# State-space block: chunks prepared all at once or inside the scan loop

**Profiler page.** One profiled execution on the slowest core, in us unless ns is written; L12 is line 12 of the kernel. 1 busy time (PEld: TensorE's weight loads), 2 busy tenths in 40 slices (PEclk: granted clock), 3 DMA queues, 4 the chain that ended last, 5 costly groups with the idle time before them and its releaser, 6 DMA issues. The chain is left out here.

```text
span 973.4 us, 12307 instructions
## 1 busy us (share of the span) xinstructions
PE 771.3 (79%) x4172; PEld 492.2 (51%) x4172; DVE 631.1 (65%) x1186; ACT 351.2 (36%) x619; POOL 567.0 (58%) x481
## 2 busy tenths in 40 slices
PE   5688899467459999899581993989898985699993
PEld 3244455243159998799481331323232322458992
DVE  5588788689923332232167569999999987642335
ACT  4356577323113332233100365444434420122323
POOL 3886622333356777777654006999999961461333
PEclk9689999879869999999895986999999998599997
DMA  2968496090026877774181140443554100375923
GB/s 67 192 141 181 103 234 276 10 350 1 22 49 251 248 258 229 250 262 155 54 324 36 36 126 6 102 108 108 108 108 108 64 2 0 136 272 189 304 89 87
DMA packets 68738, 137.46 MB, mean 141 GB/s; under 512 B 13063, under 2 KB 40877, under 8 KB 66500
## 3 DMA queue, kind: packets, MB, share of 16 engines
q1 hardware_dynamic: 58468, 123.12, 42.0%
q0 software_dynamic: 7616, 13.21, 5.6%
q10 hardware_dynamic: 2592, 0.34, 0.2%
HBM read 111.23 MB, written 27.83 MB: 143 GB/s over the span
## 5 line engine op out<-in xcount | busy, mean ns | idle before, releaser
L1576 POOL TENSOR_TENSOR m_dbu<-m_du,m_bs 128x1024 f32<-128x1024 f32 x64 | 148.7, 2348 | 2.6 <-DVE m_h L1760 2.6
L1920 PE MATMUL m_acc<-m_hc,identity 128*128 128x512 f32 x256 | 127.8, 623 | 25.2 <-DVE m_hc L1771 25.0
L1760 DVE TENSOR_TENSOR_SCAN m_h<-m_da,m_dbu 128x1024 f32<-128x1024 f32 x64 | 144.2, 2272 | 0.4 <-ACT m_da L1650 0.4
L1192 DVE TENSOR_TENSOR e_a<-e_px,e_silu 128x480 f32<-128x480 f32 x64 | 42.1, 658 | 138.9 <-ACT e_silu L1145 138.9
L1650 ACT ACTIVATE m_da<-m_delta,m_nega 128x510 f32<-128x510 f32 x128 | 83.0, 680 | 109.7 <-DVE m_h L1760 109.7
L1081 POOL DMA_INDIRECT e_g<-expert_rows,row_table x80 | 76.8, 960 | 41.5 <-issue 23.5
L484 DVE TENSOR_REDUCE a_mx<-a_s 128x2 f32<-128x512 f32 x128 | 84.3, 688 | 24.2 <-PE a_s L595 22.0
L1920 PEld LDWEIGHTS m_acc<-m_hc,identity 128*128 128x128 f32 x256 | 44.2, 191 | 105.4 <-DVE m_hc L1771 57.8
L1096 POOL DMA_INDIRECT pick_results<-e_out,row_table x80 | 79.3, 991 | 26.9 <-issue 23.4
L434 ACT ACTIVATE a_pt<-a_s 128x512 f32<-128x512 f32 x128 | 73.2, 598 | 40.6 <-PE a_s L608 39.0
L1145 ACT ACTIVATE e_silu<-e_px 128x480 f32<-128x480 f32 x64 | 36.5, 570 | 110.4 <-PE e_px L1292 110.4
(11 more groups left out here) (346 smaller groups left out, 1423.3 us busy)
## 6 DMA issues: line engine op xcount, KB each, us to landing
w<-in_w1T_dram SPq DMA_DIRECT2D x16, 1536.0 KB, 12.6
s_w<-in_wts_dram SPq DMA_DIRECT2D x22, 768.0 KB, 5.1
m_bs<-state_inputs SPq DMA_DIRECT2D x16, 1024.0 KB, 8.1
w<-in_w2T_dram SPq DMA_DIRECT2D x16, 768.0 KB, 14.1
pick_results<-a_zero SPq DMA_DIRECT2D x16, 512.0 KB, 10.0
e_z<-pick_results SPq DMA_DIRECT2D x16, 512.0 KB, 10.7
a_bounce<-a_part SPq DMA_DIRECT2D x8, 768.0 KB, 5.0
m_cs<-state_inputs SPq DMA_DIRECT2D x16, 256.0 KB, 3.3
```

The source lines that it names most:

```text
L1576: pool.tensor_tensor(dBu[m % SRING][:], du[:, :, c * CH:(c + 1) * CH], row, ALU.mult).then_inc(dBu_ready, 1)
L1760: v.tensor_tensor_scan(hst[m % SRING][:].rearrange("p h t -> p (h t)"), dA[m % 2][:].rearrange("p h b t -> p (h b t)"), dBu[m % SRING][:]. ...
L1920: x = pe.matmul(acc[h][:], ident[:], hC[m % HRING][:, h, :], start=False, stop=(n == DS - 1))
```

**Timings so far.**

| what | value |
|---|---|
| time, median of three runs | 980.12 us |
| the profiled execution: time / span in the trace | 975.41 us / 973.4 us |
| busy over the span: PE, DVE, ACT, POOL | 79%, 65%, 36%, 58% |
| scans (`m_h`), DVE | 64, 2272 ns each, 0.4 us idle before them in all |
| read-outs (`m_hc`), DVE | 48, 1189 ns each |
| adding states up (`m_acc`), PE | 256 instructions, 127.8 us busy |
| `m_dbu`, POOL | 64, 2348 ns each |

**Task.**

```python
def _mamba(h, ...):
    xz = h @ in_proj_w
    u, z = jnp.split(xz, 2, axis=-1)
    u = jax.nn.silu(_causal_dwconv(u, conv_w, conv_b))
    x_dbl = u @ x_proj_w
    dt, Bm, Cm = jnp.split(x_dbl, [DT_RANK, DT_RANK + D_STATE], axis=-1)
    delta = jax.nn.softplus(dt @ dt_w + dt_b)
    A = -jnp.exp(A_log)
    dA = jnp.exp(jnp.einsum('bld,dn->bldn', delta, A))
    dBu = jnp.einsum('bld,bln,bld->bldn', delta, Bm, u)
    # scan over tokens: h = dA * h + dBu ; y = sum_n h * C
    ...
    y = ys.transpose(1, 0, 2) + u * D
    y = y * jax.nn.silu(z)
    return y @ out_proj_w
# around it: layernorm, h + (h @ sq_w + sq_b), y * (y @ srw_w + srw_b), residual, layernorm
```

**Modification.** Before the loop only chunk 0 is prepared up to its `delta`, and chunk 1 up to its convolution. The rest of the preparation and each finished chunk's output projection and second gate are issued between the units of the loop. They share one PSUM bank, `side`; the C row has one bank, where it had two. `delta`, `du` and the B/C rows hold two chunks instead of four; `lost` and `logs` of the softplus lie in SBUF. GpSimd takes 19 of the 64 read-outs, where it took 16. The first norm for the residual is made by ScalarE inside the loop. Weights are waited for one by one.

```diff
-BRING = 3
+BRING, CRING = 3, 2
-SHARE = 4
+POOLED = [(2, 5, 8, 11, 14)] * (NCH - 1) + [(2, 6, 10, 13)]
...
-        pC = [psum(f"pc{i}", [P, CH]) for i in range(2)]
+        pC, side = psum("pc", [P, CH]), psum("side", [P, CH])
...
-        lost = [x[:].rearrange("p h b t -> p h (b t)") for x in dA]
+        SIDE = bank[3]
...
 # gpsimd, in the loop
+                if n == 14 and c + 1 < NCH:
+                    delta_u(c + 1)
...
 # scalar, in the loop, behind the two exponentials of the unit
+                more = c + 1 < NCH
+                if n == 1 and more:
+                    u_part(c + 1, SIDE)
+                if n in (2, 3, 13, 14):
+                    act.wait_ge(centre_ready, 1)
+                    first_norm(c * TPC + (2, 3, 13, 14).index(n))
+                if n == 4 and c:
+                    out_part(c - 1, SIDE)
+                if n == 5 and more:
+                    rows_part(c + 1, SIDE)
+                if n == 6 and more:
+                    act.wait_ge(dBu_ready, DS * c)
+                    size(c + 1, 0, SIDE)
+                    raw(c + 1, 0, SIDE)
+                if n == 7 and more:
+                    size(c + 1, 1, SIDE)
+                    raw(c + 1, 1, SIDE)
+                if n == 8:
+                    z_part(c, 0)
+                    if more:
+                        e_part(c + 1)
+                if n == 9 and more:
+                    ln_part(c + 1)
+                if n == 10:
+                    z_part(c, 1)
+                if n == 12:
+                    z_gate(c)
+            out_part(NCH - 1, bank[4])
...
 # vector, in the loop, behind advance(m + 1), read_out(m) and gated(c - 1)
+                if c + 1 < NCH:
+                    if n == 7:
+                        lose(c + 1)
+                    if n == 8:
+                        keep(c + 1)
+                    if n == 9:
+                        add_logs(c + 1)
+                    if n == 10:
+                        finish(c + 1)
+                if c and n == 8:
+                    gate(c - 1, SIDE)
+                if c + 2 < NCH and n == 11:
+                    convolve(c + 2, DC - 1, SIDE)
+                    for k in range(DC - 1):
+                        convolve(c + 2, k, SIDE)
...
 # tensor: the C row, and in the loop behind add(m, c, n)
             def broadcast(m, c, n):
-                j = dve_unit(m)
-                if j > 1:
-                    pe.wait_ge(hC_ready, j - 1)
-                pe.matmul(pC[j % 2][:], ident[0:BCR, DS + n:DS + n + 1].to_broadcast([BCR, P]),
+                j = dve_units(m)
+                if j:
+                    pe.wait_ge(hC_ready, j)
+                else:
+                    pe.wait_ge(conv_ready, 2)
+                pe.matmul(pC[:], ident[0:BCR, DS + n:DS + n + 1].to_broadcast([BCR, P]), rowsBC[:, c % 2],
...
+                if n == 0 and c:
+                    if more:
+                        pe.wait_ge(u_ready, DH * (c + 2))
+                    project(c - 1, SIDE)
+                if n == 1 and more:
+                    if c:
+                        pe.wait_ge(out_ready, c)
+                    dbc(c + 1, SIDE)
+                if n == 2 and more:
+                    pe.wait_ge(dt_ready, c + 2)
+                    dl(c + 1, 0, SIDE)
+                if n == 3 and more:
+                    pe.wait_ge(raw_ready, DH * (c + 1) + 1)
+                    dl(c + 1, 1, SIDE)
+                if n == 4:
...
+                    z(c, 0, SIDE)
+                if n == 6:
...
+                    z(c, 1, SIDE)
+                if n == 7 and c:
...
+                    through_srw(c - 1, SIDE)
+                if n == 9 and c + 2 < NCH:
+                    pe.wait_ge(z_read, DH * (c + 1))
...
+                    u_second(c + 2, SIDE)
+                if n == 12 and c + 2 < NCH:
+                    pe.wait_ge(conv_ready, c + 3)
+                    u_first(c + 2, SIDE, (0, 1))
+                if n == 13 and c + 2 < NCH:
+                    u_first(c + 2, SIDE, (2, 3))
+                if n == 9 and not more:
...
+                    turn_back(0, SIDE)
```

More of the change, by code:

```diff
@@ L1415, in mamba @@
         hC = [sb(f"hc{i}", [P, DH, CH]) for i in range(HRING)]
-        logs = (hC[0][:], hC[1][:], gT[:, 0:DH], gT[:, DH:2 * DH])
         acc = [psum(f"acc{h}", [P, CH]) for h in range(DH)]
-        pC = [psum(f"pc{i}", [P, CH]) for i in range(2)]
+        pC, side = psum("pc", [P, CH]), psum("side", [P, CH])
         dA = [psum(f"da{i}", [P, DH, 2, S]) for i in range(2)]
-        bank = ([x[:] for x in (*acc, *pC)]
+        bank = ([x[:] for x in (*acc, pC, side)]
                 + [x[:, h].rearrange("p b t -> p (b t)") for x in dA for h in range(DH)])
-        lost = [x[:].rearrange("p h b t -> p h (b t)") for x in dA]
+        SIDE = bank[3]
         vecs = {"g": 0, "b": 1, "sq_b": 2, "srw_b": 3, "scale": 4, "conv_b": 6, "dt_b": 8, "D": 10}
@@ L1459, in units, with pool_units, dve_units @@
                 yield m, m // DS, m % DS
-        ZE = DH * NCH // 2
-        z_bank = [1, 4, 5, 6, 0, 1, 2, 3]
         def on_pool(m):
-            return m % SHARE == SHARE - 1
-        def dve_unit(m):
-            return m - m // SHARE
+            return m % DS in POOLED[m // DS]
+        def pool_units(m):
+            return sum(on_pool(k) for k in range(m))
+        def dve_units(m):
+            return m - pool_units(m)
         def wait_read_out(eng, m):
             if on_pool(m):
-                eng.wait_ge(pool_hC_ready, m // SHARE + 1)
+                eng.wait_ge(pool_hC_ready, pool_units(m) + 1)
@@ L1475, in wait_read_out, with tokens @@
             else:
[L1476 to L1486, removed]
+                eng.wait_ge(hC_ready, dve_units(m) + 1)
+        def tokens(c):
+            return slice(c * CH, (c + 1) * CH)
+        pooled = [m for m in range(UN) if on_pool(m)]
@@ L1507, in spread_b, with spread_c @@
                     sp.wait_ge(dBu_ready, BG * (p - BRING + 1))
[L1508 to L1519, removed]
-                spread_b(p)
[L1521 to L1528, removed]
+                sp.dma_start(Bs[p % BRING][:], brows[c, g * BG:(g + 1) * BG, :].unsqueeze(0).to_broadcast([P, BG, CH])
+                             ).then_inc(b_loaded[p % BRING], 16)
+            def spread_c(k):
+                c, n = pooled[k] // DS, pooled[k] % DS
+                sp.wait_ge(rows_out[c], 16)
+                if k >= CRING:
+                    sp.wait_ge(pool_hC_ready, k - CRING + 1)
+                sp.dma_start(Cs[k % CRING][:], brows[c, DS + n:DS + n + 1, :].to_broadcast([P, CH])
+                             ).then_inc(c_loaded[k % CRING], 16)
+            spread_b(0)
+            spread_b(1)
+            spread_c(0)
+            spread_c(1)
+            for p in range(2, UN // BG):
+                spread_b(p)
+                for k in range(2, len(pooled)):
+                    if pooled[k - 2] // BG == p - 2:
+                        spread_c(k)
         @block.gpsimd
@@ L1543, in _ @@
             norms.roots(pool, step, 0)
+            pool.wait_ge(norms.rstd_ready, NCH)
+            step.then(pool.tensor_tensor(centre[:], norms.mean_var[:, 0, :, 0], norms.rstd[:, 0, :], ALU.mult))
+            pool.tensor_scalar(centre[:], centre[:], -1.0, 1.0, ALU.mult, ALU.mult).then_inc(centre_ready, 1)
             pool.wait_ge(vec_loaded, 16 * NVEC)
@@ L1584, in _ @@
         def _(act):
[L1585 to L1588, removed]
+            for n in ("g", "b", "sq_b"):
+                act.dma_start(col(n), io["m_" + n].unsqueeze(1)).then_inc(ln_loaded, 16)
             for n in ("conv_b", "dt_b", "D"):
@@ L1613, in dl @@
[L1613 to L1618, removed]
-            over_chunks(u, dt, dl)
-            act.wait_ge(dl_read, DH * NCH)
-            for c in range(NCH):
-                at = slice(c * CH, (c + 1) * CH)
-                act.activation(du[:, :, at], du[:, :, at], ACT.Exp, scale=-1.0).then_inc(e_ready, 1)
@@ L1636, in _, with u_part @@
-            act.wait_ge(z_read, ZE)
-            for c in range(NCH // 2):
-                at = slice(c * CH, (c + 1) * CH)
-                act.activation(SZ[:, :, at], SZ[:, :, at], ACT.Silu).then_inc(z_ready, DH)
+            def u_part(c, first):
+                act.wait_ge(first_psum, c + 1)
+                act.activation(U[:, 0, tokens(c)], first, ACT.Silu, bias=col("conv_b", 0)).then_inc(u_ready, 1)
+                act.wait_ge(conv_ready, c + 1)
+                act.activation(U[:, 1, tokens(c)], U[:, 1, tokens(c)], ACT.Silu).then_inc(u_ready, 1)
@@ new lines, in z_part, with z_gate, rows_part @@
+            def z_part(c, h):
+                act.wait_ge(z_psum, DH * c + h + 1)
+                act.activation(SZ[:, h, tokens(c)], SIDE, ACT.Copy).then_inc(z_read, 1)
+            def z_gate(c):
+                act.wait_ge(z_read, DH * (c + 1))
+                act.activation(SZ[:, :, tokens(c)], SZ[:, :, tokens(c)], ACT.Silu).then_inc(z_ready, 1)
+            def rows_part(c, x):
```

(241 more changed lines are left out.)

262 lines of the change are left out of this document (79 added, 183 removed).

**Effect.** Change in run time: +0.53%.

The changed kernel takes 984.24 us (median of 20 runs, 980.05 to 987.53), the kernel before in the same series 979.12 us: a ratio of 1.0053, 95% interval 1.0035 to 1.0072. It is slower by about 5 us.

What follows compares the result with a forecast made beforehand. The prediction took VectorE to limit the loop, with TensorE near full. Minus 45 us ahead of the loop, plus 20 VectorE work, plus 10 waits and table loads, minus 7 behind gave minus 22: 958 us, between 942 and 976.

Steps and rivals of the forecast that it cites:

- plus 30: Scan loop: plus 20 us of work added on VectorE and plus 10 us for waits and table loads.
- The first scan comes 45 us earlier: Ahead of the loop: the first scan moves from 601.7 to 557 us, a gain of 45 us.
- What moves onto VectorE in the loop is paid in full: In the loop VectorE is busy 197.3 of 198 us, so work moved onto it there costs its whole time.
- VectorE's added work is 20 us: In the loop: softplus 15 us, two convolutions 6, three gates 2, less three read-outs 3.5; sum plus 20 us.
- 12 passes of 1.23 us: In the loop: softplus of three chunks on VectorE, 12 passes at 1.23 us each, 15 us.
- 5 us of waits for TensorE: In the loop: TensorE, busy 176 of 198 us, receives about 40 us; with one C bank, 5 us of waits.
- One C bank leaves little slack: In the loop: VectorE and TensorE near full and a single C bank, part of the reason for 5 us of waits.
- 5 us for table loads on ScalarE: In the loop: about six table loads of 1.28 us per chunk exceed the slack of two dA buffers, 5 us.
- The tail shortens by 7 us: Behind the loop: last gating to last residual falls from 24 us to about 17, a gain of 7 us.
- The strongest way to the other side: In the loop: one side bank couples TensorE and ScalarE, 64 us of stalls, about 1012 us; slower by over 1%: 0.06.

**Why the prediction was wrong.**

It forecast 958 us (942 to 976), a gain of 22 us; the kernel took 984.24 us against 979.12, a loss of 5. The main cause: the scan loop became 58.0 us longer (202.7 to 260.7 us), where plus 30 had been forecast, and that used up what was gained around it, 43.3 us ahead and 8.3 us behind. Half of the 58.0 us is more work on VectorE, 30.1 us, half is VectorE idle, 27.9 us, nearly all of it (26.9 us) waiting for the C row that TensorE had not yet written. The forecast had 20 us for the first half and 10 us for the second.

- **The first scan comes 45 us earlier.** Right: 43.3 us, from 77.9 to 34.6 us after the start of the block.
- **What moves onto VectorE in the loop is paid in full.** Right for the most part: with three softplus passes of chunks 1 to 3 left out, 16.9 us of work, the loop was 15.9 us shorter in the profiled execution, but the timed runs gained 1.07%, 10.5 us (ratios to before 0.9946 and 1.0053).
- **VectorE's added work is 20 us.** Mis-sized: 30.1 us. The step that failed is "12 passes of 1.23 us": they took 1.96, 1.19, 2.47 and 2.48 us, 24.3 us in all and not 14.8. The row of 1.23 us was read where GpSimd was idle and one operand lay in PSUM. In the loop GpSimd is busy 204 of 261 us, both operands lie in SBUF, and two-input passes that began during a GpSimd product ended 1.1 us after that product did. The same passes over SBUF took 1.23 us ahead of the loop, while GpSimd stood still.
- **5 us of waits for TensorE.** This is the step that failed most. 42 us of TensorE work were added (the sum of its groups that write the side bank), as forecast (about 40), but it was taken as an average against 198 us of loop. TensorE works in order, and the added jobs crowd at the turn from chunk to chunk, ahead of the C rows. With their matmuls narrowed to 32 or 64 of 512 columns and all else alike, the waits fell from 26.9 to 8.9 us, and the kernel took 966.11 us in place of 984. With the taps (matmuls) of the next convolution merely put ahead of a C row, into 6 us in which TensorE idled, it took 971.80 us, 0.9954 of the kernel before (0.9925 to 0.9983): this order alone decided between a small gain and a small loss.
- **"One C bank leaves little slack."** Right only together with the load. The kernel before with one C bank took 979.47 us against 978.01. The kernel before with the added work put into its loop as copies that nobody waits for had 14.6 us of waits and took 1027.18 us with two banks, 21.5 us and 1035.83 us with one (loops of 253.2 and 260.4 us).
- **5 us for table loads on ScalarE.** None that the trace shows: no scan was preceded by idle time, though 20 table loads of 1.28 us stand in the loop. ScalarE is busy 141 of 261 us and takes them in the time in which it would wait for a scan.
- **The tail shortens by 7 us.** Right: 8.3 us.
- **The strongest way to the other side** named TensorE and ScalarE holding each other through the side bank, 1 us a unit and 1012 us in all. That the kernel would be slower was right, the mechanism was not: all of TensorE's idle time in the loop was ended by VectorE and none by ScalarE, and copies of the added work that use no side bank gave 21.5 us of waits, where the changed kernel has 26.9, in a loop of 260.4 us (against 260.7, with 4.6 us more work on VectorE, so that the equal length is in part luck). The other 5.4 us of waits are not explained.

TensorE's lower clock is part of the waits. The granted clock of the loop fell from 0.98 to 0.90, and behind four of TensorE's idle stretches a C row took 2.04 to 2.07 us; behind the others it took 1.12 us, once 1.49. An estimate from rows: ahead of the waits of 4.2 and 5.4 us TensorE's instructions took 2.7 and 3.9 us longer than the same ones at the full clock, and the wait of 5.6 us in chunk 0 is 3.1 us longer than those at the same place in chunks 1 and 2 (2.48 us each), together about 10 of the 26.9 us. The lower clock alone does not make the waits: with the side jobs narrowed the granted clock was 0.89, C rows of 2.07 us were there as well, and 8.9 us of waits were left. The run with the taps put early changed the order and the clock together, so the two are not separated further.

**What to carry to other kernels.**

Moving preparation into a loop pays only what the loop's engines have free at the place where it lands: add the jobs up between two results that the limiting engine needs, not over the whole loop, and put them where the in-order engine would idle anyway, ahead of the wait and not behind it. A VectorE pass priced while GpSimd is idle must be priced again if it moves beside a busy GpSimd and its operands lie in SBUF: three of the four passes here took 1.2 to 1.3 us more each. Table loads on ScalarE, which had slack, cost nothing here.

**What the runs showed of the hardware.**

- A VectorE pass of 128x1024 f32 over SBUF operands took 1.23 us (two inputs) or 0.69 us (one input) with GpSimd idle or at an operation on 128x32 only, and 2.47 or 1.96 us where a GpSimd product of 2.35 us was under way; a GpSimd product that began during such a pass took 3.33 us. Passes with one operand in PSUM kept their time.
- After 6.01 us of idle time TensorE's next C row took 2.07 us and not 1.12, at a granted clock of 0.50 (1.2 GHz). Chunk 0's loop began at a granted clock of 0.52 as well (564 to 569 us), and its first four matmuls into the sum took 3.78 us where those of chunk 1 took 1.98.
- A ScalarE table load of 1.28 us was followed by the next activation without a gap: 595.51 to 596.80 us in the trace of the changed kernel.
